# Linear attention with decay on eight cores: the state step from 128 tokens to 64, attention products in array quarters

**Trace summary.** How to read it: one execution, slowest core, us unless ns; L and a number is a source line. 1 busy time by engine, 2 the same in 40 slices (tenths; PEclk the granted TensorE clock), 3 DMA queues, 4 the chain that set the end, 5 groups by cost and what they waited for, 6 DMA issues and landing times. The chain is left out here.

```text
span 141.9 us, 4369 instructions; the slowest of 8 cores (140.4 to 141.9 us)
## 1 busy us (share of the span) xinstructions
PE 132.7 (94%) x1636; PEld 124.1 (87%) x1636; DVE 117.6 (83%) x259; ACT 90.9 (64%) x181; POOL 56.6 (40%) x89
## 2 busy tenths in 40 slices
PE   7994996999999999999999999999999989999990
PEld 7974994999979998898989898998999889999990
DVE  1878697779978999958999887599996999869882
ACT  3188999999994566055755117080699626999840
POOL 4253077892030229704405001076614375254221
PEclk9997799999999999999999999999999999999999
DMA  4699800000036000241740343203062100000224
GB/s 129 210 291 332 291 9 7 0 0 0 5 74 140 13 0 2 44 109 35 172 101 0 79 97 89 42 5 71 10 140 64 25 0 5 0 0 5 76 74 148
DMA packets 10677, 10.25 MB, mean 72 GB/s; under 512 B 1312, under 2 KB 9248, under 8 KB 10656
## 3 DMA queue, kind: packets, MB, share of 16 engines
q1 hardware_dynamic: 10368, 9.84, 26.1%
q10 hardware_dynamic: 288, 0.14, 0.5%
HBM read 4.47 MB, written 1.05 MB: 39 GB/s over the span
## 5 line engine op out<-in xcount | busy, mean ns | idle before, releaser
L680 ACT ACTIVATE yh<-yg 128x512 fp32r<-128x512 f32 (+1 forms) x9 | 5.2, 583 | 16.4 <-DVE yg L921 15.5
L451 POOL TENSOR_TENSOR yl<-yg,yh 128x512 fp32r<-128x512 f32 (+1 forms) x6 | 6.8, 1128 | 16.0 <-ACT yh L680 13.9
L741 DVE BATCH_NORM_STATS2 bn<-X 128x6 f32<-128x256 f32 x24 | 9.1, 415 | 2.2 <-DMA X<-x 2.0
L861 DVE TENSOR_TENSOR at<-ps_qk,dmask 128x512 f32<-128x512 f32 x16 | 10.2, 678 | 0.0
L490 POOL TENSOR_TENSOR rs<-ve,m_half 128x2 f32<-128x2 f32 x12 | 8.3, 696 | 3.7 <-DVE ve L751 3.0
L419 POOL TENSOR_TENSOR ksl<-ksq,ksh 128x512 fp32r<-128x512 f32 (+1 forms) x4 | 4.6, 1152 | 12.2 <-ACT ksh L619 9.8
L788 DVE SCALAR_TENSOR_TENSOR mix_k<-ring,small_sb,mix_k 128x256 f32<-128x256 f32 x16 | 7.0, 477 | 2.7 <-issue 1.3
L1116 PE MATMUL ps_num<-vv,at 128*64 128x65 f32 x256 | 9.2, 224 | 0.0
L488 POOL TENSOR_TENSOR ve<-mv,ln_eps 128x2 f32<-128x2 f32 x10 | 3.2, 316 | 14.9 <-DVE mv L747 14.8
L849 DVE STREAM_TRANSPOSE raw_<-phi_k 128x512 f32<-128x512 f32 x8 | 8.9, 1110 | 0.0
L1087 PE MATMUL ps_qk<-phi_q,phi_k 64*64 64x128 f32 (+1 forms) x256 | 8.8, 255 | 0.0
(11 more groups left out here) (151 smaller groups left out, 445.5 us busy)
## 6 DMA issues: line engine op xcount, KB each, us to landing
kt<-raw_ SPq DMA_DIRECT2D x16, 128.0 KB, 2.7
yt<-raw_ SPq DMA_DIRECT2D x24, 64.0 KB, 2.2
out<-X SPq DMA_DIRECT2D x8, 128.0 KB, 2.1
X<-x SPq DMA_DIRECT2D x3, 256.0 KB, 7.2
xn_f<-xn_f SPq DMA_DIRECT2D x12, 64.0 KB, 2.1
phi_k<-w_k SPq DMA_DIRECT2D x1, 512.0 KB, 8.1
phi_q<-w_q SPq DMA_DIRECT2D x1, 512.0 KB, 9.0
qd<-w_v SPq DMA_DIRECT2D x1, 512.0 KB, 9.7
```

The costliest lines, as they stand in the source:

```text
L451: eng.tensor_tensor(in_blocks(yl[c % 2], half), yg[:, :, cols_of(half)].rearrange("p n (d t) -> p n d t", t=ROWS), in_blocks(yh[c % 2], ha ...
L680: act.activation(in_blocks(yh[c % 2], half), yg[:, :, cols_of(half)].rearrange("p n (d t) -> p n d t", t=ROWS), ACT.Copy).then_inc(s_yh, w ...
L741: last = dve.bn_stats(bn[:, at_, z, :], X[:, Z * g + z, :])
L861: last = dve.tensor_tensor(at[:, :, e, :], ps_qk[e][:, :, :], dmask[:, :, e, :], ALU.mult)
```

**Timings so far.**

| | before |
|---|---|
| time, median of 3 | 144.03 us (143.61 to 144.1) |
| span of the profiled execution, slowest core | 141.9 us |
| spans of the 8 cores | 140.4 to 141.9 us |
| PE busy | 132.7 us (94%), 1636 instructions |
| PEld busy | 124.1 us (87%) |
| DVE busy | 117.6 us (83%), 259 instructions |
| ACT busy | 90.9 us (64%), 181 instructions |
| POOL busy | 56.6 us (40%), 89 instructions |
| `Sd<-S,power` on POOL (L501) | 6 of 128x260, mean 629 ns |
| `vv<-ring` on ACT (L674) | 8 of 128x512, mean 594 ns |
| mask scans on DVE (L711), power scans (L720) | 8 of 403 ns, 4 of 464 ns |
| granted TensorE clock, core 4 | 0.988 over the span, 1.00 in every stretch from 20 us on |

**Reference program.**

```python
def ffn(x):   # on layernorm(x); the same weights both times
    xp = shift_by_one_token(x)
    r = sigmoid((mu_r * x + (1 - mu_r) * xp) @ W_r.T)
    k = (mu_k * x + (1 - mu_k) * xp) @ W_k.T
    return r * (square(relu(k)) @ W_v.T)

def attn(x):  # on layernorm(x)
    q, k, v = phi(x @ W_Q.T), phi(x @ W_K.T), x @ W_V.T   # phi(u) = elu(u) + 1, each 8 heads of 64
    def step(S, z, qt, kt, vt):
        S = gamma * S + outer(kt, vt)
        z = gamma * z + kt
        return S, z, (qt @ S) / (sum(z * qt) + 1e-6)
    outputs = scan(step, q, k, v)
    return (outputs * sigmoid(x @ W_g_w.T + W_g_b)) @ W_O.T

x = x + 0.5 * ffn(layernorm(x))
x = x + attn(layernorm(x))
x = x + 0.5 * ffn(layernorm(x))
```

**Change tried.** The state is advanced every 64 tokens (15 times in place of 7) over four buffers of S. `scores` makes only the 64x64 block of a half against itself; the block of the second half against the first is gone, and the second half takes it through the state. `numerators` is split into `within` and `across`; products of `at` and v and of k and v go over 64 rows in place of 128. For head pairs 2 and 3 the halves of k and v lie swapped (k is projected with its halves in reverse order, v is moved across partitions by ACT in three instructions in place of one), so that four products fall on the four quarters of the array. Mask and power rows are 64 long, the mask multiplication is one DVE instruction of 128x512 in place of two, `state` takes two tiles of the ring, and `s_add` is one or two instructions, by where its two banks lie. The lists of all engines are in another order; that of PE is shown.

```diff
+STATES = 4
...
 PE_ORDER = ...
-warm:12 turn:0 warm:8 ffn_k:0a ffn_k:0b turn:1 ffn_r:0 ffn_v:0a turn:2 ffn_v:0b ffn_k:1 ffn_r:1 ffn_v:1 b_turn:0
-ffn_r:2 turn:3 q:0 k:0 q:1 g:0 g:1 ffn_k:2 k:1 ffn_r:3 ffn_k:3 v:0 scores:0 ffn_v:2 k:2 q:2 k:3 q:3 g:2 state:0
-numer:0 scores:1 v:1 ffn_v:3 g:3 v:2 scores:2 numer:1 state:1 v:3 k:4 q:4 k:5 q:5 v:4 scores:3 numer:2 state:2 g:4
-project:0 v:5 scores:4 numer:3 state:3 q:6 k:6 v:6 scores:5 numer:4 state:4 project:1 k:7 q:7 g:5 project:2 project:3
-scores:6 numer:5 state:5 turn:4 g:6 g:7 turn:5 scores:7 numer:6 state:6 v:7 project:4 numer:7 y_turn:6 project:5
-y_turn:7 ffn_r:4 ffn_k:4 project:6 turn:6 project:7 ffn_k:5 ffn_r:5 ffn_v:4 turn:7 ffn_k:6 ffn_v:5 ffn_r:6 ffn_k:7a
-ffn_k:7b ffn_v:6 ffn_r:7 ffn_v:7a ffn_v:7b
+warm:12 turn:0 warm:8 ffn_k:0a ffn_k:0b turn:1 ffn_v:0a ffn_r:0 ffn_v:0b turn:2 ffn_k:1 ffn_r:1 ffn_v:1 b_turn:0
+turn:3 ffn_k:2 q:0 ffn_r:2 q:1 k:0 ffn_v:2 v:0 k:1 ffn_k:3 g:0 g:1 k:2 q:2 k:3 g:2 ffn_r:3 g:3 scores:0 state:0 q:3
+ffn_v:3 within:0 scores:1 across:0 v:1 v:2 v:3 state:1 within:1 scores:2 across:1 k:4 q:4 k:5 v:4 q:5 project:0
+state:2 within:2 scores:3 across:2 g:4 k:6 q:6 state:3 scores:4 within:3 project:1 across:3 state:4 k:7 v:5 v:6
+state:5 within:4 scores:5 across:4 q:7 project:2 project:3 turn:4 within:5 scores:6 across:5 g:5 g:6 state:6 scores:7
+within:6 turn:5 across:6 v:7 g:7 project:4 within:7 state:7 y_turn:6 project:5 across:7 ffn_r:4 y_turn:7 ffn_k:4
+project:6 turn:6 project:7 ffn_k:5 ffn_r:5 ffn_v:4 turn:7 ffn_k:6 ffn_v:5 ffn_r:6 ffn_k:7a ffn_k:7b ffn_v:6 ffn_r:7
+ffn_v:7a ffn_v:7b
...
+def tiles_of(order):
+
+    for step, n in steps(order):
+        if step == "state":
+            yield from ((step, *n, r) for r in range(2))
+        elif step not in ("warm", "scores", "within", "across"):
+            yield (step, *n)
+
+
+TILES = list(tiles_of(PE_ORDER))
...
-        ring = [ctx.enter_context(nc.psum_tensor(f"ring{b}", [P, 512], F32)) for b in range(RING)]
-        ps_qk = [ctx.enter_context(nc.psum_tensor(f"ps_qk{e}", [P, PT, P], F32)) for e in range(2)]
+        ring = ctx.enter_context(nc.psum_tensor("ring", [P, RING, 512], F32))
+        ps_qk = ctx.enter_context(nc.psum_tensor("ps_qk", [P, 2, 512], F32))
...
-        dmask = sb("dmask", [P, PT, 2, P])
-        power = sb("power", [P, PT, P + 1])
+        dmask = sb("dmask", [P, PT, 2, HALF])
+        power = sb("power", [P, PT, HALF + 1])
...
-        at = sb("at", [P, PT, 2, P])
-        S = pair("S", [P, PT, V1])
+        at_ = sb("at", [P, 2, 2 * PT * HALF])
+        at = at_[:, 0, :].rearrange("p (d e t) -> p d e t", e=2, d=PT)
+        S = [sb(f"S{b}", [P, PT, V1]) for b in range(STATES)]
...
+            if before == "state":
+                return s_S, min(2 * m[0] + 2, 2 * NC - 1)
...
+        def swapped(d):
+
+            return int(d >= PT // 2)
+
+        def half_of(h):
+
+            return slice(HALF * h, HALF * h + HALF)
+
+        def state_part(c, d, h):
+
+            r = h ^ swapped(d)
+            at_ = (h * 2 + d % 2) * V1
+            return tile("state", c, r)[:, at_:at_ + V1]
+
+        def state_of(c, h):
+
+            cols = slice(2 * h * V1, 2 * (h + 1) * V1)
+            first, then = (bank_of["state", c, h ^ side][0] for side in range(2))
+            if abs(then - first) == 1:
+                return [(slice(0, 2), ring[:, first::then - first, cols][:, 0:2, :])]
+            return [(slice(side, side + 1), ring[:, bank:bank + 1, cols]) for side, bank in enumerate((first, then))]
...
-                              power[:, pairs, 1:P + 1].unsqueeze(2).broadcast_to([P, 2, Z, P]), ALU.mult).then_inc(s_qd, 1)
+                              power[:, pairs, 1:HALF + 1].unsqueeze(2).broadcast_to([P, 2, 2 * Z, HALF]), ALU.mult).then_inc(s_qd, 1)
...
             if c:
                 eng.wait_ge(s_kd, c)
-            if c:
-                eng.wait_ge(*filled("state", c - 1))
+                eng.wait_ge(*filled("state", c - 1, 1))
             of_chunk = kt[:, :, :].rearrange("p (e b) (d z f) -> p z d e b f", e=2, d=PT, z=Z)[:, c % Z]
             eng.tensor_tensor(kd[:, :].rearrange("p (d e b f) -> p d e b f", d=PT, e=2, b=2), of_chunk,
-                              dmask[:, :, :, P - 1:P].unsqueeze(4).broadcast_to([P, PT, 2, 2, ROWS]), ALU.mult).then_inc(s_kd, 1)
+                              dmask[:, :, :, HALF - 1:HALF].unsqueeze(4).broadcast_to([P, PT, 2, 2, ROWS]), ALU.mult).then_inc(s_kd, 1)
...
+            for h in range(2):
+                pool.wait_ge(s_fold, h + 1)
+                pool.affine_select(out=fold[:, :], in_=fold[:, :], compare_op=ALU.not_equal, fill=1.0,
+                                   base=-HALF * h, pattern=[[-1, HALF]], channel_multiplier=1).then_inc(s_fold, 1)
...
-            def state_decay(c):
-
-                pool.wait_ge(s_S, c)
+            def state_decay(n):
+
+                pool.wait_ge(s_S, n)
                 pool.wait_ge(s_power, 1)
-                pool.tensor_tensor(Sd[:, :, :], S[c % 2][:, :, :], power[:, :, P:P + 1].to_broadcast((P, PT, V1)),
+                pool.tensor_tensor(Sd[:, :, :], S[n % STATES][:, :, :], power[:, :, HALF:HALF + 1].to_broadcast((P, PT, V1)),
...
             def values(c):
...
                 if c >= 4:
                     act.wait_ge(s_num, c - 3)
-                    act.wait_ge(*filled("state", c - 4))
-                act.activation(vv[c % 4][:, :, 0:DK], tile("v", c)[:, :].rearrange("p (h e) -> p h e", h=H), ACT.Copy).then_inc(s_vv, 1)
+                    act.wait_ge(*filled("state", c - 4, 1))
+                got = tile("v", c)[:, :].rearrange("p (h e) -> p h e", h=H)
+                act.activation(vv[c % 4][:, 0:PT, 0:DK], got[:, 0:PT, :], ACT.Copy)
+                for f in range(2):
+                    last = act.activation(vv[c % 4][half_of(f), PT:H, 0:DK], got[half_of(1 - f), PT:H, :], ACT.Copy)
+                last.then_inc(s_vv, 1)
...
             def masked(c):
...
-                for e in range(2):
-                    last = dve.tensor_tensor(at[:, :, e, :], ps_qk[e][:, :, :], dmask[:, :, e, :], ALU.mult)
-                last.then_inc(s_at, 1)
-
-            def s_add(c):
-
-                dve.wait_ge(*filled("state", c))
-                dve.wait_ge(s_const, 12)
-                if c:
-                    dve.wait_ge(s_Sd, c)
-                    dve.wait_ge(s_num, c)
-                got = tile("state", c)[:, 0:PT * V1].rearrange("p (d f) -> p d f", d=PT)
-                new = S[(c + 1) % 2][:, :, :]
-                if c:
-                    dve.tensor_tensor(new, Sd[:, :, :], got, ALU.add).then_inc(s_S, 1)
-                else:
-                    dve.tensor_copy(new, got).then_inc(s_S, 1)
+                dve.tensor_tensor(at[:, :, :, :].rearrange("p d e t -> p e d t"), ps_qk[:, :, 0:PT * HALF].rearrange("p e (d t) -> p e d t", d=PT),
+                                  dmask[:, :, :, :].rearrange("p d e t -> p e d t"), ALU.mult).then_inc(s_at, 1)
+
+            def s_add(n):
+
+                c, h = divmod(n, 2)
+                for r in range(2):
+                    dve.wait_ge(*filled("state", c, r))
+                if n:
+                    dve.wait_ge(s_Sd, n)
+                if c + h >= 2:
+                    dve.wait_ge(s_num, c + h - 1)
+                new = S[(n + 1) % STATES][:, :, :].rearrange("p (b d) v -> p b (d v)", b=2)
+                old = Sd[:, :, :].rearrange("p (b d) v -> p b (d v)", b=2)
+                for sides, got in state_of(c, h):
+                    last = dve.tensor_tensor(new[:, sides, :], old[:, sides, :], got, ALU.add) if n else dve.tensor_copy(new[:, sides, :], got)
+                last.then_inc(s_S, 1)
...
-            def by_width(step, n, w, d0, data, high_ready, low_ready, half=None):
+            def by_width(step, n, w, d0, data, high_ready, low_ready, half=None, crossed=False):
+
+                def moving(t, k):
+                    return of_k(t, k).rearrange("p z (h t) -> p z h t", h=2)[:, :, ::-1, :] if crossed else of_k(t, k)
...
+                        ((moving(xh, k), moving(xl, k)), (wh[w][:, k, cols], wl[w][:, k, cols]), high_ready(k), low_ready(k))
...
-                by_width(m, i, m, 2 * h, (xth[g % 2], xtl[g % 2]), lambda k: (s_xth, g + 1), lambda k: (s_xtl, g + 1))
+                by_width(m, i, m, 2 * h, (xth[g % 2], xtl[g % 2]), lambda k: (s_xth, g + 1), lambda k: (s_xtl, g + 1),
+                         crossed=m == "k" and swapped(2 * h))
...
             def scores(c):
...
                 for d in range(PT):
-                    for e in range(2):
-                        rows = slice(DK * e, DK * e + DK)
-                        for f in range(2):
-                            some = slice(HALF * f, HALF * f + HALF)
-                            last = pe.matmul(ps_qk[e][some, d, HALF * f:P], qk["k"][par][rows, d, tokens][:, some],
-                                             qk["q"][par][rows, d, tokens][:, HALF * f:P], start=True, stop=True)
```

(115 more changed lines are left out.)

82 lines of the change are left out of this document (38 added, 44 removed).

**Effect.** Change in run time: +2.4%.

The changed kernel takes **147.97 us** (median of 4, 147.16 to 148.92) against 144.06 us (143.61 to 144.2) for the kernel before: ratio 1.0242, 95% interval 1.0198 to 1.0286. It is slower by 3.9 us by the medians and by 3.5 us by the ratio. The kernel before was measured again beside each group of experiments, so its time differs a little from one to the next.

What follows compares the result with a forecast made beforehand. The prediction took TensorE to bound the kernel from 40 to 110 us, with DVE close behind. Cheaper attention products would save 8.8 us of TensorE, 5.5 us reaching the end: 138.5 us, range 135.0 to 142.5.

Steps and rivals of the forecast that it cites:

- TensorE bounds the attention stretch: From 40 to 110 us: TensorE busy 69.48 of 70 us at full clock, DVE 61.34 close behind.
- the attention products lose 8.8 us of TensorE: Eight chunks: 3.04 to 1.85 us each, 9.5 us saved, less 0.4 for chunk 0's state products and 0.2 for last state.
- DVE, net a little lighter, becomes nearly as tight: In the 40 to 110 us stretch: DVE loses 2 to 4 us net, reaching 58 to 59 beside TensorE's 61.
- 5.5 of 8.8 us reach the end: Whole kernel: 5.5 us of TensorE's 8.8 us saving shortens the time, the rest lost as waits.
- POOL has room for more: In the attention stretch: POOL, busy 25.64 of 70 us, gains eight decays of 629 ns and has room.
- The strongest way to the other side: At `across`: state late through POOL and DVE, 0.7 us and more at 15 updates, leaving 146 us; slower overall given 0.10.

**Why the prediction was wrong.**

The prediction was 138.5 us (135.0 to 142.5) with 0.85 for faster; the kernel took 147.97 us against 144.06 us. **Main cause: the reordered step lists of the engines, at the start and at the end of the kernel. With the first part of the lists and the ends of those of DVE and POOL put back as before, one POOL step moved and the 64-token products kept, the kernel took 144.30 us against 144.92 us: the loss is gone, 4.1 us by the ratios.** The other way round, the kernel before with its own products in the new lists took 152.36 us against 144.84 us, 7.5 us more, and the 64-token products give back 4.0 us of that.

- *That TensorE bounds the attention stretch, nearly full.* Right: 69.48 of 70 us busy before.
- *That the attention products lose 8.8 us of TensorE, as 80 products a chunk at 0.023 us.* Right in kind, too large. A chunk fell from 3.04 to 2.23 us by its starts, not to 1.85, and all chunks from 23.6 to 17.2 us. The records in the trace were read as matmuls and the scores halved, while a float32 matmul leaves two records here: the code's 16 scores were 32 records before and are 32 after, and a chunk has 128 records, not 80. At 0.023 us each, 128 would have left a gain of 0.1 us; it was luck that a record then cost 0.017 us. The term would have been 0.8 us x 8, less about 0.8 us for what chunks 0 and 7 gain, some 5.7 us by one chunk's starts. Between kernels in the same lists 4.0 us of it reached the time.
- *That DVE, net a little lighter, becomes nearly as tight, and 5.5 of 8.8 us reach the end.* This is the step that failed. DVE did not become tight: in the 70 us where it had been busy for 61.34 us it is now busy for 56.32. The share that reaches the end, about two thirds, was near what the same lists show (4.0 of some 6 us). But the sum put everything outside the attention products at nothing, though the diff rewrites the order of all engines. TensorE's start ran 2.5 to 3.3 us late before the first recurrence step, with waits of 0.65 to 0.69 and 0.61 to 0.65 us on every core for low parts of `w_v` and `mix_r` that the new lists make late. The last stage, from the last transpose of `xn_f` to the last matmul, grew from 10.5 to 13.0 us. And TensorE waited 1.06 to 1.75 us on every core for `yh`, the high part of the gated output of chunk 5.
- *That POOL has room for more.* It has room in time, 25.64 of 70 us busy, and went to 42.38. The prediction counted 5 us of decays there; POOL gained 22.3 us over the kernel, much of it work moved from DVE. And a POOL instruction that reads SBUF held up a DVE instruction with two SBUF inputs beside it: low parts of 0.42 us took 1.43 and 1.51 us beside a residual addition of 1.3 to 1.6 us on POOL. Summed over DVE, what its instructions took above the shortest of their kind is 7.6 to 9.4 us per core, against 1.9 us before, of which 0.8 us in both is no stretch by POOL (two divisions that always take 1.08 us). With only the ends of the DVE and POOL lists put back the last stage took 10.4 us again. The Trainium skill says so in "SBUF — State Buffer", section "Who interferes with whom": a DVE instruction with two SBUF inputs contends with a GpSimd instruction that reads SBUF, and the shared ports are an exclusive lock. By that rule, the trace agrees: `mix_k` on DVE, which has one input in PSUM, kept its 0.45 to 0.47 us at 111.3 us beside a `kd` of 1.07 us on POOL.
- *The strongest way to the other side: TensorE stalls at across, the products of q with the state, for a late state, 0.7 us at each of 15 updates, 146 us.* The side was right and the reason in the main wrong. From the first to the last scores TensorE had 6.7 us of excess gaps against 7.6 before. With all 14 decays of the state left out the kernel took 149.59 and 150.69 us, not less. The recurrence isn't free all the same: on five of eight cores TensorE waits 1.17 to 1.52 us near 91 us for a state addition on DVE that itself waits for a decay on POOL, and without the decays that is left on two cores, at about 0.8 us.

How far the lists explain it: with the start and the ends put back, the first scores start 1.7 us earlier and the last stage is 2.6 us shorter, beside 4.1 us by which the time falls; in the profiled execution, at 145.49 us the longest of nine, 1.6 us were lost again from the first to the last scores. With chunk 5's y transposed on TensorE as well, so that its late chain of flip on DVE, DMA move and gating goes, the kernel took 142.61 against 144.26 us. That last comparison is with a kernel that has one more edit than the lists alone.

Open: moving one POOL step away from the gating of chunk 4 on DVE cured that collision (1.7 to 0.7 us) but not the wait for `yh` behind it, so there the collision is not what holds TensorE. That the late chain of flip and move does is argued from the run that took it away, whose gain lies mostly elsewhere. Open too is why single cores lose when the decays are left out (cores of one execution from 141.8 to 148.9 us), and why the 64-token products, put by hand into the old lists, took 175.75 us.

**What to carry to other kernels.**

Where a diff rewrites the issue order along with the arithmetic, give the order its own term and its own rival: the arithmetic here was worth 4 us, the order cost 7.5, and the two depended on each other. Before moving elementwise work to an idle POOL, look at what DVE runs beside it, and whether that has two SBUF inputs. Count what one record of a row stands for before scaling a cost by a count.

**What the runs showed of the hardware.**

- A record of a 64x64 float32 product with 64 or 65 columns (a product leaves two) takes 0.015 us by its starts when four products fall on four quarters (32 records in 0.49 us). The same products with the state took 0.62 us at 112.3 us in the kernel before, where the quarters came in another order (both column halves of one row half, then of the other). The Trainium skill, "TensorEngine Tiling (Array Packing)", section "Key Properties", has different tiles load weights and multiply in parallel; the trace agrees, 32 records of 0.22 us each (the first four up to 0.27) starting within 0.49 us.
- A DVE elementwise instruction with two SBUF inputs that started within a POOL elementwise instruction of 128x256 or more, with over 0.45 us of it left, ended a fixed time after the POOL instruction did. In the profiles of all nine kernels, eight cores each, that holds without exception: 0.28 or 0.29 us in 98 cases of 128x256 (0.42 us alone, 1.43 at 135 us in the kernel after), 0.54 to 0.56 us in 207 cases of 128x512 (0.67 alone, 1.69 at 107 us). So what it loses is what is left of the POOL instruction, not a share of its own length. Beside the POOL instruction of 128x2 (`rs<-ve,m_half`, 0.7 us) it lost nothing, in 76 cases, and with one input in PSUM a DVE instruction of 128x256 took 0.38 to 0.50 us beside any.
- On two of eight cores the granted clock fell from 2.4 to 1.2 GHz for 3.4 us after TensorE had waited there, 1.06 us on one and 1.54 us on the other; on the first, 12 products that take 1.42 us at 2.4 GHz took 2.63. Waits of 1.15 to 1.75 us on the other six left the clock at 2.4 GHz.
